# A projection split later, preparation behind maximum and bias, last scores ahead of transposes

**Profiler page.** The page is one execution under the profiler, slowest core; times in us unless marked ns, Lnnn a source line. Parts: engine busy times, 40 slices in busy tenths (PEclk is TensorE's granted clock), DMA queues, the critical chain, the costliest instruction groups (busy, mean ns, idle before and its releaser), DMA issues.

```text
span 648.3 us, 11295 instructions
## 1 busy us (share of the span) xinstructions
PE 639.7 (99%) x4023; PEld 559.0 (86%) x4023; DVE 454.5 (70%) x1271; ACT 239.4 (37%) x515; POOL 132.8 (20%) x263
## 2 busy tenths in 40 slices
PE   8999999999999999999999999999999999999998
PEld 4787888879787899999999998888889889889888
DVE  5977676767747376876876866777776767767553
ACT  5423233332324343434444444343332332333321
POOL 1213040332102323432332322211010110100100
DMA  7480011000000000000000000000000000000001
GB/s 248 135 261 1 2 51 48 2 1 0 1 0 1 1 1 1 2 2 1 1 2 1 2 2 1 1 2 1 8 27 33 1 32 32 0 32 0 33 1 66
DMA packets 17020, 16.73 MB, mean 26 GB/s; under 512 B 1744, under 2 KB 16464, under 8 KB 16976
## 3 DMA queue, kind: packets, MB, share of 16 engines
q1 hardware_dynamic: 15600, 14.33, 6.7%
q10 hardware_dynamic: 1376, 1.84, 0.8%
HBM read 11.96 MB, written 4.19 MB: 25 GB/s over the span
## 4 chain that ended last, share of the span: by engine, by line
PE 90%; DVE 5%; ACT 1%; DMA 1%; issue 1%; ACTq 0%; DVEq 0%
PE s L320 38%; PE q L768 20%; PE q L1517 8%; PE s L1490 7%; PE s L1438 3%; PE q L1438 3%; PE q L1504 3%; PE q L291 2%; DMA moe_raw_gu<-in_w_up 1%; PE q L300 1%; PE q L333 1%; DVE moe_gu L608 1%; DVE moe_hid L614 1%; DVE moe_h_lo L619 1%; PE s L1016 1%
## 5 line engine op out<-in xcount | busy, mean ns | idle before, releaser
L320 PE MATMUL s<-xt_hi,gu_hi 128*128 128x512 f32 x384 | 123.5, 402 | 0.0
L517 ACT ACTIVATE moe_h_hi<-moe_hid 128x512 fp32r<-128x512 f32 x96 | 60.7, 632 | 167.1 <-DVE moe_hid L614 166.7
L320 PE MATMUL s<-xt_lo,gu_hi 128*128 128x512 f32 x384 | 120.9, 395 | 0.1
L320 PE MATMUL s<-xt_hi,gu_lo 128*128 128x512 f32 x384 | 120.6, 395 | 0.0
L608 DVE TENSOR_TENSOR moe_gu<-moe_sg,s 128x512 f32<-128x512 f32 x96 | 65.7, 685 | 72.2 <-PE s L320 40.0
L768 PE MATMUL q<-dn_hi,moe_h_hi 128*128 128x256 f32 x384 | 109.5, 285 | 1.5 <-DVE moe_h_lo L619 1.2
L768 PE MATMUL q<-dn_hi,moe_h_lo 128*128 128x256 f32 x384 | 106.9, 278 | 0.0
L768 PE MATMUL q<-dn_lo,moe_h_hi 128*128 128x256 f32 x384 | 106.9, 278 | 0.0
L320 PEld LDWEIGHTS s<-xt_lo,gu_hi 128*128 128x128 f32 x384 | 72.0, 187 | 17.7 <-DVE xt_lo L248 0.4
L320 PEld LDWEIGHTS s<-xt_hi,gu_lo 128*128 128x128 f32 x384 | 72.0, 187 | 17.5
L320 PEld LDWEIGHTS s<-xt_hi,gu_hi 128*128 128x128 f32 x384 | 68.7, 188 | 15.2 <-issue 0.5
(11 more groups left out here) (228 smaller groups left out, 1064.6 us busy)
## 6 DMA issues: line engine op xcount, KB each, us to landing
x<-in_x SPq DMA_DIRECT2D x7, 512.0 KB, 3.5
out<-x SPq DMA_DIRECT2D x7, 512.0 KB, 2.9
moe_raw_gu<-in_wq SPq DMA_DIRECT2D x3, 512.0 KB, 7.7
moe_raw_gu<-in_proj SPq DMA_DIRECT2D x3, 512.0 KB, 4.7
wq_proj<-in_w_down SPq DMA_DIRECT2D x1, 768.0 KB, 10.8
moe_raw_gu<-in_w_gate ACTq DMA_DIRECT2D x1, 640.0 KB, 7.1
moe_raw_gu<-in_w_up ACTq DMA_DIRECT2D x1, 640.0 KB, 8.9
wk<-in_wk SPq DMA_DIRECT2D x1, 512.0 KB, 4.0
```

The costliest lines, as they stand in the source:

```text
L320: last = self.nc.tensor.matmul(out, self.w[a][:, k, block_of], b[:, par, k, :], start=i == 0, stop=i == len(terms) - 1)
L517: nc.scalar.activation(h_hi[:, par, fb, :], hid[:, fb % 2, :], ACT.Copy).then_inc(hi_done, 1)
```

**Timings so far.**

- time of the profiled execution: 650.07 us
- its span: 648.3 us
- granted TensorE clock: 1.0
- PE, matmul: 639.7 us, 99%
- DVE: 454.5 us, 70%
- ACT: 239.4 us, 37%
- POOL: 132.8 us, 20%
- chain that ended last: PE 90%, DVE 5%, ACT 1%, DMA 1%

**Task.**

```python
x = x + 0.5 * moe(layernorm(x))     # 8 experts of 96 features, the best 2 weighted by softmax
x = x + attention(layernorm(x))     # 16 query heads, keys and values of 4 groups repeated
x = x + 0.5 * moe(layernorm(x))

# attention: one causal score matrix over the sum of all heads
Q = x @ WQ.T + bQ; K = tile(x @ WK.T + bK); V = tile(x @ WV.T + bV)
attn = softmax(where(causal, -inf, Q @ K.T)) / sqrt(128)
return (attn @ V) @ proj
```

**Patch.** In the last chunk of the first stage ScalarE's high part of the projection is made after the two transposed halves of the projection instead of ahead of the chunk; GpSimd's low part of it waits for the high part. In attention, VectorE does the second stage's statistics, normalisation and choice of the best two after the step's maximum and bias instead of ahead of them, and the bias is one `scalar_tensor_tensor` instead of a `tensor_scalar` with two pointers. At the head of a batch (`g % QT == 0`) TensorE transposes the tile of g + 4 after the scores instead of ahead of them, and ScalarE copies it after the exponentials. In the last step the scores come ahead of the transposes of the probabilities of step 30, the second stage's first gate product comes ahead of the values of step 30, and ScalarE's pair weights come after the exponentials.

```diff
@@ -532,6 +532,7 @@
                     fold.router_high(act)
                     for k in range(KD):
                         fold.proj_t_high(act, k, misc_ps)
+                    fold.part_high(act, "proj", [(folded, 2 * (R - 1))])
                     fold.part_high(act, "bv", [(att_in, 16 * 9)])
                     fold.part_high(act, "bq", [(bq_folded, R - 1)])
                     fold.part_high(act, "wk", [(wk_ready, 2), (dn_made, CT * (CHUNKS - 1))])
@@ -583,8 +584,6 @@
             with act.Fori(0, (CHUNKS - 2) // 2) as j:
                 chunk(2 * j + 1, 1, False)
                 chunk(2 * j + 2, 0, False)
-            if fold is not None:
-                fold.part_high(act, "proj", [(folded, 2 * (R - 1))])
             chunk(CHUNKS - 1, 1, True)
             if fold is not None:
                 fold.act(act)
@@ -1288,19 +1287,21 @@
                 if not early(g):
                     if g + 1 < STEPS:
                         v_high(g + 1)
-                    if g == STEPS - 1:
-                        prep.pair_weights(act, 0)
                 if g % 2 and g + 1 < STEPS:
                     y_high((g + 1) // 2)
                 if early(g):
                     v_high(g + 1)
-                elif g + AHEAD < STEPS:
+                elif g + AHEAD < STEPS and g % QT:
                     xt_high(g + AHEAD)
                 if g == STEPS - 2:
                     for k in range(KD):
                         prep.xt_high(act, 0, 0, k, prep_banks[k])
                 if g < STEPS:
                     exps(g)
+                if g % QT == 0 and g + AHEAD < STEPS:
+                    xt_high(g + AHEAD)
+                if g == STEPS - 1:
+                    prep.pair_weights(act, 0)
             load_table(nc, act, warm, ACT.Silu)
 
         @block.vector
@@ -1350,8 +1351,8 @@
                 dve.wait_ge(max_done, g + 1)
                 dve.wait_ge(v_f_done, g + 1)
                 c = v_f[:, g % 2, SHIFT:SHIFT + 1]
-                nc.vector.tensor_scalar(bias[:, g % 2:g % 2 + 1], neg_max[:, g % 2:g % 2 + 1], c, c,
-                                        ALU.subtract, ALU.add).then_inc(bias_done, 1)
+                nc.vector.scalar_tensor_tensor(bias[:, g % 2:g % 2 + 1], neg_max[:, g % 2:g % 2 + 1], c, c,
+                                               ALU.subtract, ALU.add).then_inc(bias_done, 1)
 
             def pt_low(g, r):
                 k = min(CT, g % QT + 1 - r * CT)
@@ -1397,13 +1398,6 @@
                     v_value(g + 1)
                 if before_scores and g + AHEAD + 1 < STEPS:
                     normalise(g + AHEAD + 1)
-                if g == STEPS - CT:
-                    prep.statistics(dve, 0)
-                if g == STEPS - CT + 1:
-                    prep.normalise(dve, 0)
-                if g == STEPS - 1:
-                    prep.top_two(dve, 0, prep_bank)
-
                 short = g % QT <= CT and g < STEPS
                 if short:
                     maximum(g)
@@ -1420,6 +1414,12 @@
                 if not short and g < STEPS:
                     maximum(g)
                     exp_bias(g)
+                if g == STEPS - CT:
+                    prep.statistics(dve, 0)
+                if g == STEPS - CT + 1:
+                    prep.normalise(dve, 0)
+                if g == STEPS - 1:
+                    prep.top_two(dve, 0, prep_bank)
                 if g > 0:
                     inverse(g - 1)
                 if g == STEPS - 2:
@@ -1530,21 +1530,27 @@
                     v(g + 1)
                 if early(g) and g + AHEAD < STEPS:
                     transposes(g + AHEAD)
+                if g == STEPS - 1:
+                    pe.wait_ge(prep.xt_lo_done, KD)
+                    scores(g)
                 if g > 0:
                     prob_transposes(g - 1)
                 if g % 2 and g + 1 < STEPS:
                     y((g + 1) // 2)
-                if not early(g) and g + AHEAD < STEPS:
+                if not early(g) and g % QT and g + AHEAD < STEPS:
                     transposes(g + AHEAD)
                 if g == STEPS - 2:
                     pe.wait_ge(v_f_done, STEPS)
                     for k in range(KD):
                         prep.transpose(0, k, prep_banks[k])
-                scores(g)
+                if g < STEPS - 1:
+                    scores(g)
+                if g % QT == 0 and g + AHEAD < STEPS:
+                    transposes(g + AHEAD)
+                if g == STEPS - 1:
+                    prep.first_gate(pe, s_ps[0][:, 0:CN])
                 if g > 0:
                     values(g - 1)
-            pe.wait_ge(prep.xt_lo_done, KD)
-            prep.first_gate(pe, s_ps[0][:, 0:CN])
             prob_transposes(STEPS - 1)
             prep.first_up(pe, s_ps[1][:, 0:CN])
             values(STEPS - 1)
```

**Outcome.** Change in run time: +0.29%.

The changed kernel took 652.25 us (median of 9 runs, 651.58 to 653.19) against 650.38 us for the kernel before, run beside it (650.01 to 650.76); the ratio is 1.0029, with a 95% interval of 1.0019 to 1.0039. It is slower, where 648.7 us was forecast. The profiled execution took 651.81 us, its span is 649.9 us, and the granted TensorE clock is 1.0 as before.

The account below looks back on a forecast made before the run. TensorE was taken to bound the kernel, busy 639.7 of 648.3 us, so only its waits could be won. The terms 0.9 + 1.0 - 0.9 + 0.4 = 1.4 us gave 648.7 us, 8 times in 10 between 647.4 and 650.0.

Parts of the forecast that it names:

- the other bias instruction: Attention's bias on VectorE, computed by a different instruction: claimed to meet no wait, 0 us.
- the projection split: Last chunk of first expert stage: projection's high and low parts made after its transposes, about 0.9 us saved.
- The order at a batch's head: Attention, head of each batch: transposes of the tile ahead moved behind the scores, claimed to meet no wait, 0 us.
- h_lo ahead of the down product: First expert stage's last chunk: h_lo ends before TensorE comes to it, about 0.9 us saved.
- Nothing was to be given back in the chunk: First expert stage's last chunk: the moved split meets other splits where TensorE is not waiting, 0 us given back.
- the way to lose: Last chunk: GpSimd's 2.39 us split slows VectorE or later splits; with normalisation costing its full 1.75 us, 650.4 us.
- Statistics behind the maximum in step 28: End of attention: statistics moved behind the bias remove TensorE's 0.98 us wait for the exponentials, 1.0 us saved.
- The value copy behind the normalisation: Step 31's value copy, before the second stage's transposes: some 1.0 us later, TensorE waits, 0.9 us lost.
- Last scores ahead of the transposes: End of attention: the last scores fill the second wait for probabilities, 0.4 us saved.

**Why the prediction was wrong.**

The forecast was 648.7 us, a gain of 1.4 us; measured were 652.25 us against 650.38, a ratio of 1.0029 (1.0019 to 1.0039). A loss of over 0.2% had been given a chance of 0.05.

**The main cause is the bias instruction, which the prediction had put at zero.** The step that failed: the other bias instruction, a `scalar_tensor_tensor` with two tensors in SBUF for a `tensor_scalar` with one tensor and two pointers, was said to meet no wait. The old instruction took 272 to 276 ns in all 32 steps. The new one takes 220 ns as a rule but 560 to 780 ns in 9 steps, all at the head of a batch, where steps are short and TensorE soon comes to wait for the exponentials behind the bias. In each of these 9 GpSimd subtracts the high part of the values from the values (0.65 to 0.76 us) at the same time, and the bias ends with it. With the old instruction put back alone the kernel took 649.56 us, 2.7 us less; with the new instruction alone in the kernel before it took 653.15 us, 2.6 us more. With the same new instruction reading one of its tensors from PSUM instead of SBUF, all 32 took 217 to 220 ns and the kernel 649.25 us. So it is the second tensor read from SBUF, beside GpSimd's subtraction, that costs the time: of the 3.21 us that the heads of the four batches lose in the changed kernel's trace, 2.4 to 2.8 us go with the bias.

The Trainium skill, page "SBUF — State Buffer", section "Who interferes with whom", states this: "A DVE instruction with two SBUF inputs contends with a GpSimd instruction that reads SBUF". By that rule the new bias, with two tensors in SBUF, would stand still, and the one with a tensor in PSUM would not; the traces agree, with 0.78 us at most against 0.22 us. One row does not follow it: with the new bias alone in the kernel before, a bias took 0.22 us within a GpSimd power of 128x4 elements in SBUF that is recorded as 1.01 us long.

**The clue was in the prediction's own rows.** They show h_lo, VectorE's low part of the experts' hidden features and a subtraction of two SBUF tensors, at 1.89 us instead of 0.69 us beside GpSimd's 2.39 us subtraction. I used this for the projection split and did not ask which other instruction the change gives two tensors from SBUF. For the bias the prediction gave no reason for its zero. With one element on each partition it looks too small to cost anything; but the wait is not the instruction's own size but what is left of GpSimd's operation (0.32 us in all where, with the new bias alone, the bias began 0.35 us into a subtraction of 0.65 us).

**The order at a batch's head was put at zero too, and costs some tenths.** In the first batch ScalarE copies the transposed tile only after the exponentials, its low part on VectorE comes later, and TensorE waits 0.55 us for that before the first probabilities' transposes. With the old order put back alone the kernel took 651.43 us, 0.8 us less; with the old bias in place the order cost 0.4 us (649.56 against 649.2 us). In both pairs the intervals overlap; the traces show the cost, 0.65 and 0.28 us less lost at the heads with the old order. From the first down product behind the fold, ahead of the first batch, to the first product made for the scores of steps 2 and 3 lie 14.64 us with the old bias and the new order, against 14.20 us before; the head of the second batch takes the time of before (299.30 to 307.07 us against 299.32 to 307.09).

**The other steps held as a sum, and less so one by one.** With the old bias and the old order both put back the kernel took 649.2 us, ratio 0.9978 (0.9969 to 0.9987): 1.4 us saved, as forecast, with 0.9 to 2.0 us in the interval. That the sum agrees is luck in part. The terms found below make 0.91 - 0.69 + 1.24 - 0.43 + 0.22 = 1.25 us, where a give-back that was put at nothing and a loss that was put too high cancel; and in the trace of that kernel the same starts, set against their place ahead of the change, make 0.9 us.
- h_lo ahead of the down product: 0.9 us forecast, 0.91 us between the traces.
- Nothing was to be given back in the chunk; 0.69 us was. GpSimd's later subtractions met another h_lo, 1.56 us long at 223.24 where its neighbours, and the same h_lo before, take 0.69 us. VectorE's and ScalarE's chain to the normalised tile behind the fold thus came only 0.45 us earlier than before (236.12 to 235.67 us), of which 0.41 us was there ahead of the change, and TensorE, earlier by more, waits for it. The prediction had named this as the way to lose.
- Statistics behind the maximum in step 28: 1.0 us forecast, 1.24 us found between the starts of the products around it.
- The value copy behind the normalisation: 0.9 us lost by forecast, 0.43 us found. The copy starts 1.90 us later than before (418.63 against 416.73), TensorE's transposes of probabilities just ahead of those that need it 1.18 us later (417.88 against 416.70), so the copy fell back by 0.7 us against TensorE, and not by 1.0 us; and it had not been just in time, but had ended 0.2 us ahead (417.17 against 417.41).
- Last scores ahead of the transposes: 0.4 us forecast, 0.22 us found. The 0.39 us wait is filled, and 0.22 us of waiting stands before the last transposes instead.

**What stays open.** No run moved GpSimd's subtraction away from the bias, so that GpSimd holds VectorE up is read from the nine matching ends, and from the run with one tensor in PSUM. That run also read one tensor less that GpSimd reads and multiplied instead of subtracting; no run parts these from the place of the tensor, though two slow rows that share no tensor with GpSimd speak against the first (the h_lo of 1.89 us, and a bias of 0.49 us with the new bias alone). How much of the give-back in the chunk is the slow h_lo alone was not run by itself.

**What to carry to other kernels.**

When an instruction on VectorE is exchanged for one that does the same work, compare where its inputs lie as well as its duration: here a second tensor from SBUF tied it to GpSimd's subtractions of the same moment. One slow row in a trace, here an h_lo at 1.89 us beside a GpSimd operation, is a warning for every instruction with inputs like it, tiny ones on the critical path first of all. An operation that is moved out of one way should be followed to what it meets at its new place: the subtractions that had slowed one h_lo slowed another.

**What was new about the hardware.**

A VectorE instruction on one element for each partition can take 0.78 us instead of 0.22 us, three and a half times as long, for a GpSimd operation of 0.75 us beside it. Its record even began first: in the first batch's second step the bias starts at 255.87 us and GpSimd's subtraction at 255.89 us, and still the bias ends at 256.65 us, with GpSimd's 256.64 us.

```profile
255.87 0.78 DVE L1354 SCALAR_TENSOR_TENSOR att_bias<-att_neg_max,att_v_f 128x1 f32<-128x1 f32 x1
...
255.89 0.75 POOL L1230 TENSOR_TENSOR att_v_lo<-att_v_f,att_v_hi 128x264 fp32r<-128x264 f32 x1 [1.15 <-ACT att_v_hi L1262]
```

These rows are of the kernel after. The Trainium skill, page "SBUF — State Buffer", section "SBUF: two separate sides", says that whichever starts first gets the shared ports and the other blocks; by the recorded starts it was here the one that started 0.02 us earlier that stood still. The spans on GpSimd are rough, so these 0.02 us may be within the profile's error. A `tensor_scalar` with two pointers on one element, started in the same instant as GpSimd's subtraction, took 0.27 us and did not stand still. That holds for the small one alone: in the kernel before, attention's normalisation, a `tensor_scalar` with two pointers on 128x256, took 0.49 to 0.81 us in 13 of the 14 steps where it met the same subtraction, and 0.40 to 0.42 us elsewhere.

```profile
259.38 0.65 POOL L1231 TENSOR_TENSOR att_v_lo<-att_v_f,att_v_hi 128x264 fp32r<-128x264 f32 x1 [0.19 <-ACT att_v_hi L1263]
...
259.54 0.65 DVE L1319 TENSOR_SCALAR att_xn<-x,att_mv,att_rstd 128x256 f32<-128x256 f32 x1
```

So one tensor from SBUF did not keep a wide instruction free.
